# Turning the layout of a tile's vectors in SBUF: vector outermost, sample innermost

### Which function is being tuned?

```python
def reference(r_dense, ids, tbl_0, ..., tbl_25, W_top1, b_top1, W_top2, b_top2, W_top3):
    e = jnp.stack([tbl_0[ids[:, 0]], tbl_1[ids[:, 1]], ..., tbl_25[ids[:, 25]]], axis=1)
    T = jnp.concatenate([r_dense[:, None, :], e], axis=1)      # 512 x 27 x 128
    Z = jnp.einsum('bnd,bmd->bnm', T, T)
    iu0, iu1 = jnp.triu_indices(27, k=1)
    z = Z[:, iu0, iu1]
    h = jnp.concatenate([z, r_dense], axis=1)
    h = jnp.maximum(h @ W_top1 + b_top1, 0.0)                   # 479 -> 512
    h = jnp.maximum(h @ W_top2 + b_top2, 0.0)                   # 512 -> 256
    y = h @ W_top3
    return y
```

### What was edited?

`vectors` is declared as dimensions x vectors x samples in place of dimensions x samples x vectors. The copies of ScalarE wrote elements 27 floats (108 bytes) apart and now write 128 floats in a run for each vector. A gram matmul read 27 floats in a run, as weights and as moving operand, and now reads 27 floats that lie 128 floats (512 bytes) apart. Shapes, counts and order of the instructions stay as they are.

```diff
-        vectors = sb("vectors", [DIM, TILE, VECTORS])
+        vectors = sb("vectors", [DIM, VECTORS, TILE])
...
                 for g in range(HALF):
                     for q in range(QUADS):
-                        v = vectors[:, q * GROUPS + h * HALF + g, :]
+                        v = vectors[:, :, q * GROUPS + h * HALF + g]
                         last = pe.matmul(gram[q * QUAD:q * QUAD + VECTORS, h, g, 0:VECTORS], v, v,
                                          start=True, stop=True)
...
         def set_columns(k):
 
             a = KEPT + SETS[k][0]
-            return vectors[:, :, a:a + len(SETS[k])].rearrange("p b v -> p v b")
+            return vectors[:, a:a + len(SETS[k]), :]
 
         def late_columns(j):
             a = 1 + EARLY + LATE_SETS[j][0]
-            return vectors[:, :, a:a + len(LATE_SETS[j])].rearrange("p b v -> p v b")
+            return vectors[:, a:a + len(LATE_SETS[j]), :]
...
             def take_kept(t, a, b):
 
-                return act.copy(vectors[:, :, a:b].rearrange("p b v -> p v b"),
+                return act.copy(vectors[:, a:b, :],
                                 kept[:, a:b, bass.ds(t * TILE, TILE)])
```

### What did one profiled run look like?

How to read it: one execution, slowest core, us unless ns; L and a number is a source line. 1 busy time by engine, 2 the same in 40 slices (tenths; PEclk the granted TensorE clock), 3 DMA queues, 4 the chain that set the end, 5 groups by cost and what they waited for, 6 DMA issues and landing times.

```text
span 142.3 us, 3745 instructions
## 1 busy us (share of the span) xinstructions
PE 101.2 (71%) x1536; PEld 91.0 (64%) x1536; DVE 62.5 (44%) x174; ACT 79.7 (56%) x149; POOL 67.5 (47%) x74
## 2 busy tenths in 40 slices
PE   5707968598193936006899989659969459899594
PEld 5506756478083936006799979439967259898592
DVE  3344656548293637034698930077002930018300
ACT  4313280839566360080982989556992693946621
POOL 1577877876078728700000007777777777300000
PEclk9999999869997799655589999995999856999999
DMA  2544444444344469833373301122122222100000
GB/s 51 147 152 157 163 160 156 166 162 167 130 159 163 148 209 220 183 133 135 128 207 135 114 12 37 54 66 54 51 49 59 56 55 55 37 0 5 0 0 1
DMA packets 8107, 14.71 MB, mean 103 GB/s; under 512 B 3105, under 2 KB 5129, under 8 KB 7968
## 3 DMA queue, kind: packets, MB, share of 16 engines
q1 hardware_dynamic: 5790, 9.83, 20.8%
q0 software_dynamic: 2176, 4.46, 11.8%
q10 hardware_dynamic: 130, 0.26, 0.7%
HBM read 14.54 MB, written 0.00 MB: 102 GB/s over the span
## 4 chain that ended last, share of the span: by engine, by line
DMA 42%; POOL 15%; SPq 13%; issue 11%; PE 7%; DVE 5%; ACT 4%; POOLq 1%; DVEq 0%; ACTq 0%
DMA table_sb<-table 35%; POOL rows L264 15%; DMA id_part<-ids 6%; SPq L202 4%; SPq L232 3%; DVE low L613 3%; ACT high L502 2%; SPq L200 2%; DMA rows<-table,id_part 2%; SPq L231 2%; PE turned L328 1%; ACT pairs L455 1%; POOLq L98 1%; DVE pairs L455 1%; PE kept_ps L361 1%
## 5 line engine op out<-in xcount | busy, mean ns | idle before, releaser
L264 POOL DMA_INDIRECT rows<-table,id_part x60 | 59.1, 985 | 51.6 <-DMA id_part<-ids 34.6
L405 PE MATMUL kept_ps<-onehot,high 125*128 125x384 f32 (+1 forms) x88 | 24.4, 430 | 11.9 <-ACT high L502 11.9
L502 ACT CAST high<-table_sb 125x1024 fp32r<-125x1024 f32 x11 | 11.5, 1045 | 34.5 <-DMA table_sb<-table 34.5
L622 DVE TENSOR_SCALAR onehot<-ids_sb,row_ids_sb 125x384 fp32r<-125x384 int32 (+1 forms) x77 | 27.9, 433 | 4.5 <-DMA row_ids_sb<-row_ids 3.5
L405 PEld LDWEIGHTS kept_ps<-onehot,high 125*128 125x128 f32 x88 | 18.7, 229 | 14.7 <-ACT high L502 13.5
L613 DVE TENSOR_TENSOR low<-table_sb,high 125x1024 fp32r<-125x1024 f32 x11 | 13.5, 1225 | 28.5 <-ACT high L502 28.5
L376 PE MATMUL gram<-vectors 128*27 128x27 f32 x1024 | 13.6, 202 | 14.7 <-ACT vectors L555 8.4
L376 PEld LDWEIGHTS gram<-vectors 128*27 128x27 f32 x1024 | 11.6, 113 | 16.6 <-issue 14.6
L455 ACT COPY pairs<-folded 27x64 f32<-27x64 f32 (+1 forms) x64 | 15.1, 235 | 11.5 <-DVE folded L595 10.8
L408 PE MATMUL kept_ps<-onehot,low 125*128 125x384 f32 (+1 forms) x88 | 20.4, 376 | 0.0
L408 PEld LDWEIGHTS kept_ps<-onehot,low 125*128 125x128 f32 x88 | 17.8, 211 | 1.7
(11 more groups left out here) (49 smaller groups left out, 84.3 us busy)
## 6 DMA issues: line engine op xcount, KB each, us to landing
table_sb<-table SPq DMA_DIRECT2D x11, 500.0 KB
ids_sb<-lookup_ids SPq DMA_DIRECT2D x8, 187.5 KB
w_sb<-w SPq DMA_DIRECT2D x1, 1280.0 KB, 23.2
rows<-table,id_part POOLq DMA_INDIRECT x60, 3.5
w_sb<-w SPq DMA_DIRECT2D x1, 512.0 KB, 15.5
ids_sb<-lookup_ids SPq DMA_DIRECT2D x2, 250.0 KB
dense_rows<-dense SPq DMA_DIRECT2D x1, 256.0 KB, 9.4
ids_sb<-lookup_ids ACTq DMA_DIRECT2D x1, 250.0 KB
```

The costliest lines, as they stand in the source:

```text
L264: pool.indirect_dma_start(rows[:, g, :], None, tables[GATHERED[g]], bass.IndirectOffsetOnAxis(id_part[h][:, g - a:g - a + 1], 0))\
L405: pe.matmul(out, high[i % 2][:, c, :], onehot[i % 2][:, c, a:], start=(c == 0), stop=False)
L502: act.copy(high[i % 2][:], table_sb[i][:]).then_inc(s_high, 1)
L622: dve.tensor_scalar(onehot[i % 2][:, c, a:], ids_sb[i][:, a:], row_ids_sb[:, 0, c:c + 1], None, ALU.is_equal).then_inc(s_onehot, 1)
```

### How long did it take before?

| | |
|---|---|
| median of 3 runs | 143.9 us (143.45 to 144.06) |
| span of the profiled execution | 142.3 us |
| TensorE matmul busy | 101.2 us (71%) |
| TensorE weight load busy | 91.0 us (64%) |
| VectorE busy | 62.5 us (44%) |
| ScalarE busy | 79.7 us (56%) |
| GpSimd busy | 67.5 us (47%) |
| moved by DMA | 14.71 MB |

### What did the forecast say?

Transfers, not ScalarE, were taken to bound the kernel until the last tile's gathers end. The sum was 143.9 + 1.3 for the gram's first half + 0.1 for short waits, less 0 to 0.1 gain: 145.2 us, range 143.5 to 149.2.

### Did it help?

The edit cost 2.9% of the run time.

The changed kernel takes 148.29 us (median of 4 runs, 147.01 to 150.47); the kernel before, run beside it, 143.95 us. The medians are 4.3 us apart. The ratio is 1.0293 (95% interval 1.023 to 1.0356); it leaves out the run of 150.47 us, 2.4% above the fastest, and the other three have a median of 147.71 us. The profiled execution is the one of 147.71 us; its span is 145.7 us, against 142.3 us.

The account below looks back on a forecast made before the run.

Parts of the forecast that it names:

- the copies of ScalarE halve: ScalarE copies of 128x512 into vectors, 1208 ns stepped against 614 ns for an activation writing runs; 12 to 15 us given back.
- hardly any of it reaches the end: After the last rows land, ScalarE's last copy runs beside TensorE's work until 125.7 us; counted gain 0 to 0.1 us.
- the rival by which TensorE reads the step at no cost: Gram matmuls bound by passes or issue, so time stays at 143.9 us; chance given for same 0.31.
- the step doubles the gram: Gram matmuls reading 512 bytes apart: estimated from ScalarE's doubled time per element; first half of last tile 1.3 to 2.6 us.
- The term of the sum for the first half of the last tile: Cost added on the path by the last tile's first gram half with stepped reads: 1.3 us.
- the second half of the last tile hides behind VectorE's work on the first: Last tile's second gram half, at doubled cost, stays hidden behind VectorE's work on the first half and adds nothing.
- The rival of a gram at four times the cost: Last tile: both halves take about 10.3 us, second fold starts near 136.1 us, kernel about 149.7 us; no separate chance given.
- nothing of the change lies on the stretch in which the gathers set the pace: Thirty gathers run back to back from tile 2's ids at 84.5 us to last rows at 123.9 us; no cost there.
- VectorE's work on the first half would keep its length: Last tile: VectorE's work on the first half hides the second; the sum has no term for that work growing longer.

### Why was the prediction right on the direction and short on the size?

The main cause: each gram matmul reads its 27 floats 512 bytes apart, as weights and as moving operand, which takes the gram of a half tile from 1.24 us to 3.35 us and, while it runs, holds back ScalarE, GpSimd and in part VectorE. With the stepped reads alone, on the old copies, the kernel took 148.58 us; with the new copies alone, on reads in runs, 143.66 us; the kernel before took 143.66 us beside them. The change as a whole took 148.29 us against 143.95 us.

- That the copies of ScalarE halve, that this frees 12 to 15 us of ScalarE, and that hardly any of it reaches the end: right, with 16.3 us freed (31.5 us of copies into `vectors` before, 15.2 us after). A copy of 128x512 went from 1208 ns to 588 ns, and with the new copies alone the ratio was 0.9992 (0.9958 to 1.0026). ScalarE had slack, since the gathers and table loads set the pace until the last rows land, and the last gram waits for a slice of layer 1 anyway.
- That a stepped read slows the gram: right; the rival by which TensorE reads the step at no cost fell. That the step doubles the gram, taken from ScalarE's stepped writes: too small. The factor is 2.7. Each operand adds about 1 us to a half on its own (2.25 us with the weights stepped, 2.23 us with the moving operand stepped, 3.35 us with both), so a gram that steps both pays twice. The term of the sum for the first half of the last tile was set at 1.3 us and measured 2.1 us.
- That the second half of the last tile hides behind VectorE's work on the first: right as to TensorE, even at 3.3 us. It ended at 133.2 us and VectorE was ready at 133.71 us. With the stepped reads alone on the old copies it showed by 0.27 us. The rival of a gram at four times the cost, where both halves would show, was not reached.
- That nothing of the change lies on the stretch in which the gathers set the pace: wrong, and this is the step that failed. Thirty gathers took 37.94 us instead of 36.19 us, 1.75 us more, all of it while the grams of tiles 1 and 2 ran, where one gather instruction took up to 1.32 us instead of 0.94 us. With the stepped reads alone on the old copies the gathers lost 1.3 us beside these grams.
- That VectorE's work on the first half would keep its length: wrong in the changed kernel. Its two copies beside the second half took 1.03 and 0.91 us instead of 0.28 and 0.38 us, 0.7 us on the path. With only the second halves stepped they took 1.15 and 1.08 us, and the kernel lost 1.2 us though the gram time of those halves was hidden. With the stepped reads on the old copies they took 0.38 and 0.40 us. What decides it is open.

The sum as it should have been: 2.1 us for the first half, 0.7 us for VectorE and 1.75 us for the gathers is 4.5 us; the medians are 4.3 us apart. The forecast of 145.2 us had the first of these at 1.3 us and missed the other two, both costs of other engines. The range of 143.5 to 149.2 us held 148.29 us by luck: the only case worked out for such a time was a gram at four times the cost (149.7 us, above the range), and the gram cost 2.7 times, which alone makes about 146 us (an estimate, 143.9 + 2.1). The rest came from other engines held back, which no term named.

One thing was given back and counted for nothing: the granted clock in 92 to 118 us rose from 0.84 to 1.00, when TensorE was busier with the longer gram, but the gathers set the end of that stretch.

### What carries over to other kernels?

When a layout is turned for one engine's sake, price it at both ends, and first on the engine that reads or writes it on the path: here 9 us of busy ScalarE time in the copies from `turned` alone (17.9 to 8.8 us) bought nothing, and 2 us of gram in the last tile cost 2 us. Give the step to one operand of a matmul rather than to both; one stepped operand cost this kernel 0.7 to 1.0 us by the medians, two cost 4.3 us. When an engine is made to read with a wide step, look at what every other engine does in the same stretch, the ones on the critical chain above all.

### What did the runs show of the hardware?

- A stepped read by TensorE of both operands, 512 bytes apart, held up instructions of other engines that the change leaves alone: a ScalarE activation of 128x512 took 3.22 to 3.89 us instead of 0.60 to 0.65 us, a cast of 125x1024 from SBUF to SBUF 3.17 us instead of 1.04 us, a VectorE copy of 128x224 up to 1.18 us instead of 0.39 us, a gather's instruction on GpSimd up to 1.32 us instead of 0.94 us. In the last tile the activation began 0.11 us after the gram half and ended 0.12 us after it. It is not held until TensorE is through, though: in tile 1 it ended at 93.35 us, and the gram ran on until 95.8 us. With the stepped reads on the old copies ScalarE (a cast of 3.79 us) and the gathers (up to 1.39 us beside a gram) were held back too, but the VectorE copy took 0.39 to 0.40 us.
- The Trainium skill, "SBUF — State Buffer", section "Who interferes with whom", states that only the port pair shared by VectorE and GpSimd causes contention and that TensorE and ScalarE never wait on anyone. The measurement differs: ScalarE's 0.60 us became 3.36 us beside the gram and went back to 0.60 us when the gram read runs. With the step on one operand alone the activation took 0.63 and 0.64 us, close to the statement.
- The weights and the moving operand each pay for their own step: 1.24 us with none, 2.25 and 2.23 us with one, 3.35 us with both. Why the others are held back only in the last case is not shown; that SBUF is then taken up by TensorE's reads is the reading that fits, and it was not tested.
- The stepped gram did not follow the granted clock. With the stepped reads on the old copies the first half of the last tile took 3.20 us with TensorE granted 0.50 to 0.52 (1.2 GHz) from 127 to 130 us (124 matmuls), and the second, at 1.00 (2.4 GHz), 3.27 us (123 matmuls); eight matmuls of layer 1 just before went from 1.06 us to 1.66 us as the clock fell.
- On both operands a step of 8 bytes was free (1.25 us for a half), 16 bytes took 2.15 us, 512 bytes 3.3 us. The Trainium skill, "Advanced Engine Details and Errata", section "SBUF Cachelines", gives lines of 16 bytes, two hits on each for full speed. The halves at 8 and at 16 bytes agree with that. The step of 512 bytes cost 1.2 us more than that of 16 bytes, though neither hits a line twice; why is not shown.
